# Query and key transposes ahead of the maximum's transpose, and rope's addition on GpSimd

**Trace summary.** One profiled execution on the slowest core, in us unless ns is written; L12 is line 12 of the kernel. 1 busy time (PEld: TensorE's weight loads), 2 busy tenths in 40 slices (PEclk: granted clock), 3 DMA queues, 4 the chain that ended last, 5 costly groups with the idle time before them and its releaser, 6 DMA issues.

```text
span 639.5 us, 22369 instructions
## 1 busy us (share of the span) xinstructions
PE 510.8 (80%) x7781; PEld 390.3 (61%) x7782; DVE 453.2 (71%) x1277; ACT 302.7 (47%) x778; POOL 317.8 (50%) x532
## 2 busy tenths in 40 slices
PE   4689898889888888888888887659999999899200
PEld 2456565655556656566555554439999999899200
DVE  6658978878788787878878765855555565565387
ACT  3447565656656565565665643434333343333000
POOL 5625566565655656657464543402555555455300
PEclk9879999998999898989999996758999999999655
DMA  4101223131111211112110010532333333332498
GB/s 97 39 16 34 94 72 93 34 106 41 62 58 41 78 34 41 54 33 61 33 42 29 21 52 19 157 95 70 115 109 120 109 106 113 104 111 77 138 378 290
DMA packets 53190, 54.01 MB, mean 84 GB/s; under 512 B 10853, under 2 KB 48879, under 8 KB 53104
## 3 DMA queue, kind: packets, MB, share of 16 engines
q1 hardware_dynamic: 41696, 31.29, 17.3%
q0 software_dynamic: 6480, 16.82, 6.9%
q10 hardware_dynamic: 4928, 4.72, 2.2%
HBM read 29.31 MB, written 23.90 MB: 83 GB/s over the span
## 4 chain that ended last, share of the span: by engine, by line
PE 55%; DVE 18%; issue 12%; another core or an unknown queue 5%; DMA 4%; POOL 2%; ACT 1%; SPq 1%; DVEq 0%; POOLq 0%; ACTq 0%
PE logit_banks L1335 10%; DVE negmax L664 7%; PE logit_banks L1353 6%; PE bank L1205 6%; PE logit_banks L1165 5%; PE qkv_banks L1112 5%; PE logit_banks L1173 4%; DVE mid L644 4%; PE qkv_banks L1123 3%; PE bank L1134 3%; DMA mid<-result_rows 3%; PE qkv_banks L1104 2%; PE bank L1313 2%; PE qkv_banks L1344 2%
## 5 line engine op out<-in xcount | busy, mean ns | idle before, releaser
L562 POOL TENSOR_TENSOR mid<-mid,mask 128x512 f32<-128x512 f32 x64 | 65.3, 1041 | 119.6 <-ACT mid L958 119.6
L598 POOL DMA_INDIRECT result_rows<-w12a,blk_dest x71 | 69.6, 980 | 90.0 <-DVE w12a L893 48.9
L664 DVE TENSOR_REDUCE negmax<-logit_banks 128x16 f32<-128x1024 f32 x64 | 75.3, 1219 | 32.4 <-remote 31.2
L977 ACT ACTIVATE late<-logit_banks 128x1024 f32<-128x1024 f32 x64 | 65.5, 1025 | 22.6 <-PE logit_banks L1173 21.8
L571 POOL DMA_INDIRECT routed_rows<-xs,slots x64 | 66.0, 1031 | 19.2 <-issue 16.4
L1192 PE MATMUL bank<-late 128*32 128x64 f32 x2048 | 56.2, 222 | 20.2 <-issue 18.8
L878 DVE TENSOR_TENSOR gated<-act_h,logit_banks 128x176 f32<-128x176 f32 x71 | 24.0, 338 | 66.2 <-ACT act_h L1065 64.1
L1065 ACT ACTIVATE act_h<-logit_banks 128x176 f32<-128x176 f32 x71 | 22.6, 318 | 99.1 <-PE logit_banks L1335 92.4
L1192 PEld LDWEIGHTS bank<-late 128*32 128x32 f32 x2048 | 42.3, 109 | 39.5 <-issue 38.1
L671 DVE RECIPROCAL rden<-bank 128x256 f32<-128x256 f32 x32 | 56.1, 1752 | 3.7 <-PE bank L1198 3.7
L1335 PE MATMUL logit_banks<-w_hi,x_hi 128*128 x142 | 48.4, 341 | 8.0 <-DVE x_lo L888 6.2
(11 more groups left out here) (172 smaller groups left out, 1333.0 us busy)
## 6 DMA issues: line engine op xcount, KB each, us to landing
xb<-routed_rows SPq DMA_DIRECT2D x71, 128.5 KB, 2.1
mid<-result_rows SPq DMA_DIRECT2D x32, 256.0 KB, 4.7
x_sb<-in_x_dram SPq DMA_DIRECT2D x32, 128.0 KB
out_dram<-late ACTq DMA_DIRECT2D x16, 256.0 KB, 4.9
ctx_sb<-in_ctx_dram SPq DMA_DIRECT2D x32, 64.0 KB
mid<-mT SPq DMA_DIRECT2D x128, 4.0 KB
w12a<-in_L_ffn_W_dram SPq DMA_DIRECT2D x2, 1024.0 KB, 6.5
routed_rows<-pad_row SPq DMA_DIRECT2D x11, 128.5 KB, 4.2
```

What stands on the lines that cost most here:

```text
L562: nc.gpsimd.tensor_tensor(km[:, c], kqT[:, t.par, KC + c].rearrange("p (b k) -> p b k", b=2).unsqueeze(2).broadcast_to([P, 2, GH, N]), mas ...
L598: nc.gpsimd.indirect_dma_start(results[:, :], bass.IndirectOffsetOnAxis(ap=blk_dest[:, b.slot(RB):b.slot(RB) + 1], axis=0), y_sb[:, b.slot ...
L664: V.tensor_reduce(negmax[:, t.par, 16 * half:16 * half + 16], ps_s[:, 1024 * half:1024 * half + 1024].rearrange("p (h k) -> p h k", k=N), ...
L977: S.activation(pT[:, 1024 * half:1024 * half + 1024], ps_s[:, 1024 * half:1024 * half + 1024], ACT.Exp, scale=SCALE).then_inc(exp_done, 1)
```

**Old kernel.**

- time, median of 3 runs (lowest, highest): 644.27 us (639.76, 645.57)
- the profiled execution: time, span: 641.29 us, 639.5 us
- busy over the span: PE / DVE / ACT / POOL: 80% / 71% / 47% / 50%
- busy in 200 to 250 us: PE / DVE / ACT / POOL: 43.49 / 41.35 / 29.32 / 29.39 us
- granted clock of TensorE in 200 to 250 us: 0.96
- chain that ended last, largest lines: L1335, L664, L1353: 10%, 7%, 6%
- maximum (L664), one of two per tile: 1219 ns
- key mask (L562), one of two per tile: 1041 ns
- successive maxima start at: 267.50 and 278.88 us

**Reference program.**

```python
q = layernorm(x) @ Wq ; k, v = split(ctx @ Wkv)        # 32 heads of 8
q, k = rope(q, pos), rope(k, pos)
w = softmax(q k^T / sqrt(8))                            # per sequence and head, 64 x 64
x = x + (w v) @ Wout + bout
s = layernorm(x) @ Wg^T ; the two best experts of each row, softmax of their scores
x = x + sum over the two of  weight * ((silu(xn W1^T) * (xn W2^T)) @ W3^T)
```

**Change tried.** Six things change, all in the attention stage:

- TensorE transposes queries and keys of t+2 ahead of the maximum's transpose of t+1, no longer behind the shifted logits and the rank.
- The maximum's transpose gets its own columns of the first qkv bank, no longer bank 7.
- kqT gets a third slot.
- ScalarE copies the transposed queries and keys ahead of the maximum's copy, and runs its two exponentials one after the other, with the copy of v behind them.
- rope's addition (rotate) moves from VectorE to the head of GpSimd's body.
- GpSimd adds the bias after the scatter.

```diff
+        ps_mT = ps_qkv[0:HEADS, D + 2 * E:D + 2 * E + P]
...
-        kqT = mid[:, 1024:2048].rearrange("p (t x n) -> p t x n", t=2, x=4)
+        kqT_ring = [mid[:, 1024:1536], mid[:, 1536:2048], kqT_third[:]]
+
+        def kqT(t):
+            return kqT_ring[t.slot(3)].rearrange("p (x n) -> p x n", x=4)
...
+            def rotate(t):
+                pool.wait_ge(rope_done, t.n + 1)
+                wait_past(pool, kqT_done, t.n)
+                nc.gpsimd.tensor_tensor(rot[:], rope_a[:], rope_b[:], ALU.add).then_inc(rot_done, 1)
...
             def body(do, t):
+                do(rotate, t.plus(2))
                 if t.plus(4).within(T) or t.plus(-2).within(T):
                     pair(t)
                 do(normalise_x, t.plus(4))
-                do(add_bias, t.plus(4))
                 do(mask_keys, t.plus(2))
                 do(scatter, t.plus(-3))
+                do(add_bias, t.plus(4))
...
                 do(peak, t.plus(1))
-                do(rotate, t.plus(2))
                 do(best_scores, t.plus(-2))
...
             def copy_kqT(t):
                 act.wait_ge(kqT_done, t.n + 1)
-                wait_past(act, st_done, t.times(2, -3))
-                S.activation(kqT[:, t.par].rearrange("p x n -> p (x n)"), ps_tr[:], ACT.Copy).then_inc(kqT_sb, 1)
+                wait_past(act, st_done, t.times(2, -4))
+                S.activation(kqT_ring[t.slot(3)], ps_tr[:], ACT.Copy).then_inc(kqT_sb, 1)
...
                 do(mask_queries, t.plus(1))
+                do(copy_kqT, t.plus(2))
                 do(copy_mT, t.plus(1))
                 do(normalise_x1, t.plus(-2))
                 weights(t, 0)
 
                 do(exponential, t, 0)
-                do(copy_kqT, t.plus(2))
+                do(exponential, t, 1)
                 do(copy_v, t.plus(1))
-                do(exponential, t, 1)
...
                 pe.wait_ge(max_done, t.times(2, 2))
-                pe.wait_ge(xT_sb, upto(t.n + 3))
-                pe.wait_ge(kqT_sb, t.n + 1)
-                M.transpose(ps_tr[0:HEADS, 0:P], negmax[:, t.par, :], ident[:]).then_inc(mT_done, 1)
+                wait_past(pe, mT_sb, t.n)
+                M.transpose(ps_mT, negmax[:, t.par, :], ident[:]).then_inc(mT_done, 1)
...
+                do(transpose_kq, t.plus(2))
                 do(transpose_max, t.plus(1))
                 do(shifted_logits, t)
                 do(rank, t.plus(-2))
                 weights(t, 1)
 
-                do(transpose_kq, t.plus(2))
                 do(project_k, t.plus(3))
```

More of the change, by code:

```diff
@@ L210, in xattn_ffn_kernel @@
         gated = sb("gated", [P, 2, H])
+        kqT_third = sb("kqT_third", [P, 512])
         blk_dest = sb("blk_dest", [P, RB], I32)
@@ L562, in mask_keys @@
                     nc.gpsimd.tensor_tensor(
-                        km[:, c], kqT[:, t.par, KC + c].rearrange("p (b k) -> p b k", b=2).unsqueeze(2).broadcast_to(
+                        km[:, c], kqT(t)[:, KC + c].rearrange("p (b k) -> p b k", b=2).unsqueeze(2).broadcast_to(
                             [P, 2, GH, N]),
@@ L653, in keep_gate @@
                                        ALU.mult, ALU.add).then_inc(gate_x_done, 1)
[L655 to L658, removed]
             def peak(t):
@@ L964, in mask_queries @@
                     ins = S.activation(qm[:, t.par, :, :, h, :],
-                                       kqT[:, t.par, 0:KC].rearrange("p c (b k) -> p c b k", b=2), ACT.Copy,
+                                       kqT(t)[:, 0:KC].rearrange("p c (b k) -> p c b k", b=2), ACT.Copy,
                                        scale=mask[:, h:h + 1])
@@ L971, in copy_mT @@
                 wait_past(act, ms_in, t.times(16 * RG, -16 * RG))
-                S.activation(mT[:, t.par, :], ps_tr[0:HEADS, 0:P], ACT.Copy).then_inc(mT_sb, 1)
+                S.activation(mT[:, t.par, :], ps_mT, ACT.Copy).then_inc(mT_sb, 1)
             def exponential(t, half):
@@ L1110, in project_q @@
                 wait_past(pe, rank_read, t.n - 4)
+                wait_past(pe, mT_sb, t.n - 1)
                 for c in range(KC):
@@ L1131, in transpose_kq @@
                 pe.wait_ge(xT_sb, upto(t.n + 2))
-                wait_past(pe, mT_sb, t.n)
                 for x in range(4):
@@ L1145, in logits @@
                             ins = M.matmul(banks[r][64 * c:64 * c + 64, b * D:(b + 1) * D],
-                                           kqT[rows, t.par, c, 64 * b:64 * b + 64],
+                                           kqT(t)[rows, c, 64 * b:64 * b + 64],
                                            km[rows, c, b].rearrange("p h k -> p (h k)"), start=True, stop=True)
@@ L1165, in shifted_logits @@
                             M.matmul(banks[r][64 * c:64 * c + 64, b * D:(b + 1) * D],
-                                     kqT[rows, t.par, KC + c, 64 * b:64 * b + 64],
+                                     kqT(t)[rows, KC + c, 64 * b:64 * b + 64],
                                      qm[rows, t.par, c, b].rearrange("p h k -> p (h k)"),
@@ L1212, in rank @@
                 wait_past(pe, chosen_done, t.n)
+                pe.wait_ge(mT_sb, upto(t.n + 4))
                 pe.wait_ge(rope_done, upto(t.n + 5))
```

**Forecast.** The prediction took a four-engine loop to pace the attention stage, with TensorE's order the limit after the change. From 644 us it took 17 for the new order and 8 for the open term: 619 us, range 603 to 634.

**Effect.** Faster: a run takes 8.7% less time than it did.

The changed kernel takes 590.56 us in the median of ten runs (584.01 to 596.71) against 644.21 us before, also of ten; the ratio is 0.913, 95% interval 0.909 to 0.918. The profiled execution has a span of 589.0 us against 639.5 us.

A forecast was written before the change was run, and what follows sets the result against it.

The forecast's parts named there:

- the open term: VectorE's wait ahead of the maximum, put down to no engine: 29.8 us in 300 us, in 20 tiles; counted as about 8 us.
- a loop through four engines: Attention stage: no engine is full, this loop paces a tile at about 11.4 us, and three chains end together.
- TensorE's idle 0.77 us ahead of the maximum's transpose: TensorE's order: 0.64 us of query and key transposes fit there, saving 0.47 to 0.64 us a tile, 15 to 20 us.
- The scatter no longer falls on the logits: GpSimd: the key mask can start some 3 us earlier, so the scatter behind it no longer falls on the logits.
- TensorE full at near 10 us a tile: Attention stage limit if the scatter causes the unassigned wait and most of it goes: 45 us less in all.
- rope's addition on GpSimd: Rotating costs GpSimd about 1.0 us while VectorE takes the maximum; it should be ready in time.
- The danger named for the other side: Maximum's transpose behind a rotation GpSimd reaches 1 us late: 0.3 us more a tile, about 654 us; slower by over 1%: 0.06.

**Why the prediction was wrong.**

The main cause of the 53.7 us is the place of GpSimd's scatter, the indirect DMA of each tile's rows. Before, its two issues of about 1 us each stood beside the logits, and in 22 of 32 tiles the logits' semaphore, the signal that they are done, came 1.4 to 1.8 us after their recorded end. After, they stand beside the projections, and that semaphore is on time in the steady tiles. Putting the scatter alone back beside the logits, with all of the new order kept, took the time to 647.4 us, the time of the kernel before.

- *The step that failed is the size of the open term.* The prediction saw VectorE's wait ahead of the maximum, 29.8 us in 300 us that the profile puts down to no engine, saw that it coincided with the scatter's issue, allowed 45 us less in all if the scatter caused it, and then counted 8 us for it. It was worth about 39 us: 11.36 us a tile against 9.86 us in the same trace where no scatter held up the logits, over 26 tiles. Some 31 us of them are the hold-up itself, 1.50 us in 21 tiles, and 8 us are five tiles with a stretch of lower granted clock, which are gone as well. The tiles to price it by were in the trace: in the first ones, which have no scatter, the maximum follows the logits' start by 1.37 us, against 2.88 us later.
- *The pace is set by a loop through four engines: the maximum, the transposes of queries and keys, their copy, the key mask, the logits.* Half right. The transposes, the copy and the mask did end together with TensorE's projections, but the tile was 1.5 us longer than that loop needs, because the logits' end was held back.
- *The transposes go into TensorE's idle 0.77 us ahead of the maximum's transpose, worth 0.47 to 0.64 us a tile, 17 us in all.* They went there (0.17 us of the idle time is left), but a tile without the hold-up shrank only from 9.86 to 9.50 us: 0.36 us, about 9 us in all. This term was mis-sized too.
- *The scatter no longer falls on the logits because the mask starts some 3 us earlier.* Right: measured from the start of the maximum, the mask starts 2.7 us earlier (3.53 us after it, 6.25 us before the change), and this is what the new order was needed for. In the old order the scatter can be moved too, but each of the three places tried has a price: ahead of the key mask it held up the rank-one matmuls (622.8 us), behind the logits the attention matmuls (643.5 us), and beside the projections it held back the mask (627.3 us, 10.76 us a tile). Neither part does it alone: the new order with the scatter beside the logits gives 647.4 us, the old order with the scatter beside the projections 627.3 us, both together 590.6 us.
- *TensorE full at near 10 us a tile as the floor.* Too high: it is busy 49.5 of 50 us at 9.50 us a tile. Before the change, its 43.49 of 50 us between 200 and 250 us give 9.9 us a tile, but at a granted clock of 0.96; its 41.82 of 50 us between 300 and 350 us, at 1.00, give 9.5.
- *rope's addition on GpSimd takes about 1.0 us and is ready in time.* It takes 1.29 us, and it was in time. The danger named for the other side, that the maximum's transpose would wait for a late addition and the time be about 654 us, did not come.

Why the profile put the wait down to "remote", no engine of this core: it goes by the recorded end of the matmuls, and none of those that raise the semaphore has a recorded end near the time at which it came. The Trainium skill, Perfetto Trace Analysis, "Summary: the profiler window per engine type", says that TensorE's reported end is an estimate and that the propagation of semaphores is hidden from it. By that, the semaphore is the better witness, and this trace agrees: recorded end 277.12, maximum at 278.88 with VectorE idle.

What stays open is how the issue holds TensorE up. A plain transfer does not do it: two of the same rows and bytes, issued by SyncE beside the logits of the changed kernel, left the time at 590.5 us. The Trainium skill, DMA: Bandwidth & Descriptors, "SWDGE vs HWDGE vs iDMA", says that GpSimd writes the descriptors of its transfers into rings in SBUF, and that transfers generated in hardware, as those of SyncE, never touch that path. That would fit the difference, but it is not shown: no run here shows those rings, and a plain transfer issued by GpSimd was not tried, so that issue and indirect transfer are not told apart.

**What to carry to other kernels.**

A wait that the profile puts down to no engine is a term to be priced from the same trace: find the tiles where it is absent, see what else stands differently in them, and take the whole difference. In this kernel, an indirect transfer issued by GpSimd had a cost on TensorE where it stood beside many small matmuls whose end somebody waits for (1.5 us in each held-up tile); beside large ones with slack behind them it cost little. Try that place first. Moving an operation off the critical path can be worth less than what it lets a neighbour do: here 0.36 us a tile against 1.5 us.

**What the hardware showed that was not expected.**

- The late semaphores follow the end of the scatter's second issue, by a median of 0.52 us for the logits before, 0.52 us with the scatter put back beside them, 0.64 us for the attention matmuls when the scatter stood beside them, 0.58 us for the out projection when it ended during the second issue. Beside the small matmuls, TensorE's own instructions also come with gaps: the attention's weight loads had 48.3 us of them in 250 us with the scatter beside them, against 8.3 us in the changed kernel.
- The stretches of lower granted clock before the change cost nothing against the held-up pace. Between 283.70 and 287.10 us the clock was 0.50 (1.2 GHz), with TensorE busy throughout, and that tile took 12.95 us from logits to logits; but the logits at its end came behind the scatter's first issue and were not held up, so the next took 9.9 us, and the pair took 22.8 us, as two others do (2 x 11.36 = 22.7). Without the hold-up such a stretch would have cost its 1.6 us (12.95 against 11.36).
- The same place does not hold up every matmul. Before, the logits ended between the two issues (277.12, with the first issue over at 277.06 and the second from 277.37 on), and their semaphore was 1.74 us late. In the changed kernel it is the out projection (L1210) that ends between the two issues, and in all 21 tiles between 100 and 300 us VectorE takes its result 0.04 us after the recorded end. The logits are 32 matmuls of 32 rows by 64 columns, the out projection 4 of 128 by 128; whether their size, their number or something else makes the difference was not tested. Timeline of the changed kernel:

```profile
268.01 1.10 POOL L577 DMA_INDIRECT routed_rows<-xs,slots  x1 [0.18 <-issue]
...
268.07 1.16 PE L1210 MATMUL bank<-wout_sb,attnT 128*128 128x264 f32 x4
...
269.27 0.42 DVE L691 TENSOR_TENSOR xres<-bank,xres 128x256 f32<-128x256 f32 x1 [0.57 <-issue]
269.42 0.97 POOL L577 DMA_INDIRECT routed_rows<-xs,slots  x1 [0.30 <-issue]
```
